# Softmax attention: the two products with V of a head group at one step instead of two

## The diff under test

The second key tile of a group is multiplied with V at the same step as the first, PV_LAG = 5 steps behind the group's first step, instead of two steps later. The copy of bank 6 and its transposition come one step earlier. The number of matmuls and the buffers are the same.

```diff
-        PV_LAG, KEEP_LAG, TURN_LAG = 5, 8, 9
+        PV_LAG, KEEP_LAG, TURN_LAG = 5, 7, 8
...
                     uses = stream[t]
                     for n, kind, x in uses[:1]:
                         fill[kind](n, x)
-                    for j in range(2):
-                        g = group_at(t, PV_LAG + 2 * j)
-                        if g is not None:
+                    g = group_at(t, PV_LAG)
+                    if g is not None:
+                        for j in range(2):
                             times_v(g, j)
                     for n, kind, x in uses[1:]:
                         fill[kind](n, x)
```

## What the kernel has to compute

```python
x1 = layernorm(x, ln1_g, ln1_b)
q = (x1 @ wq).reshape(B, S, NH, dh)
k = (x1 @ wk).reshape(B, S, NH, dh)
v = (x1 @ wv).reshape(B, S, NH, dh)
scores = jnp.einsum('bqhd,bkhd->bhqk', q, k) * dh ** (-0.5)
p = jax.nn.softmax(scores, axis=-1)
attn_out = jnp.einsum('bhqk,bkhd->bqhd', p, v).reshape(B, S, H) @ wo
```

## Baseline

| | |
|---|---|
| time, median of 3 (lowest to highest) | 1351.04 us (1350.74 to 1353.31) |
| span of the profiled execution | 1351.3 us |
| first and last start of L1394 (products with V) | 622.9 us, 990.0 us |
| 720 to 760 us: busy PE, DVE, ACT, POOL | 40.00, 36.32, 27.29, 2.17 us |
| 720 to 760 us: granted clock of TensorE | 1.00 |
| 560 to 900 us: ScalarE L1326 waited for TensorE L1381 | 114.9 us, 87 times |
| 560 to 900 us: weight load of L1362 waited for VectorE L1239 | 107.1 us, 162 times, longest 0.8 us |
| 560 to 900 us: VectorE L1239 waited for TensorE L1362 | 24.3 us, 75 times |

### One profiled run, no edit

One profiled execution on the slowest core, in us unless ns is written; L12 is line 12 of the kernel. 1 busy time (PEld: TensorE's weight loads), 2 busy tenths in 40 slices (PEclk: granted clock), 3 DMA queues, 4 the chain that ended last, 5 costly groups with the idle time before them and its releaser, 6 DMA issues. The chain is left out here.

```text
span 1351.3 us, 17067 instructions
## 1 busy us (share of the span) xinstructions
PE 958.5 (71%) x5303; PEld 573.3 (42%) x5303; DVE 809.7 (60%) x2388; ACT 555.5 (41%) x961; POOL 367.5 (27%) x407
## 2 busy tenths in 40 slices
PE   2488317993989735379999999999964201999970
PEld 1264305772577633212333333333243201989870
DVE  3354972268644468268998989999447830433345
ACT  1233214133421107305666666676643101765540
POOL 7731420411422142320000000000002774443550
PEclk9999997697578877758999999999895555999995
DMA  2100021003700001950033033110017100898706
GB/s 57 53 26 0 0 96 51 1 1 113 340 0 1 1 8 48 172 109 2 1 49 48 2 49 48 29 22 2 2 28 272 32 17 23 261 291 263 221 17 190
DMA packets 75056, 99.53 MB, mean 74 GB/s; under 512 B 14463, under 2 KB 48496, under 8 KB 73930
## 3 DMA queue, kind: packets, MB, share of 16 engines
q1 hardware_dynamic: 66218, 87.71, 23.9%
q0 software_dynamic: 6624, 8.44, 2.2%
q10 hardware_dynamic: 2112, 2.10, 0.5%
HBM read 72.67 MB, written 30.74 MB: 77 GB/s over the span
## 5 line engine op out<-in xcount | busy, mean ns | idle before, releaser
L1239 DVE TENSOR_REDUCE att_maxes<-psum 128x1 f32<-128x512 f32 x512 | 324.8, 684 | 32.9 <-PE psum L1362 29.2
L1326 ACT ACTIVATE att_probs<-psum 128x1024 f32<-128x1024 f32 x256 | 248.4, 1021 | 141.9 <-PE psum L1381 140.0
L1362 PE MATMUL psum<-att_k,att_q 96*128 96x512 bf16 x512 | 186.9, 404 | 10.2 <-DVE att_vv L1233 9.8
L1381 PE MATMUL psum<-att_q,att_k 99*128 99x512 bf16 x512 | 154.8, 386 | 1.2 <-DMA att_q<-max_dram 0.9
L1394 PE MATMUL psum<-att_probs,att_vv 128*32 128x512 f32 x1024 | 137.1, 608 | 0.6 <-ACT att_probs L1326 0.6
L1846 ACT ACTIVATE moe_he<-psum,rt_b 128x256 f32<-128x256 f32 x256 | 102.1, 475 | 60.0 <-PE psum L1866 59.6
L1362 PEld LDWEIGHTS psum<-att_k,att_q 96*128 96x128 bf16 x512 | 49.8, 98 | 178.7 <-DVE att_maxes L1239 126.0
L1790 POOL DMA_INDIRECT y_dram<-moe_ye,moe_dest x79 | 81.0, 1025 | 108.6 <-issue 64.6
L1212 POOL TENSOR_SCALAR att_neg_max<-att_row_max 128x16 f32<-128x16 f32 x16 | 4.1, 254 | 349.0 <-DVE att_row_max L1246 349.0
L1866 PE MATMUL psum<-moe_xe_t,rt_w 128*128 128x128 f32 (+1 forms) x512 | 83.4, 307 | 3.4 <-DVE moe_xe_t L1817 2.9
L1824 DVE TENSOR_TENSOR moe_ye<-psum,rt_b 128x256 f32<-128x256 f32 x64 | 27.2, 424 | 97.8 <-PE psum L1872 87.6
(11 more groups left out here) (294 smaller groups left out, 1657.6 us busy)
## 6 DMA issues: line engine op xcount, KB each, us to landing
rt_w<-in_moe_w SPq DMA_DIRECT2D x128, 256.0 KB, 4.6
buf_dram<-xa SPq DMA_DIRECT2D x4, 2048.0 KB, 15.5
terms_dram<-att_terms SPq DMA_DIRECT2D x16, 384.0 KB, 5.6
att_q<-terms_dram SPq DMA_DIRECT2D x48, 128.0 KB, 4.5
att_k<-terms_dram SPq DMA_DIRECT2D x48, 128.0 KB, 7.3
ffn_tv_w<-in_tv_w SPq DMA_DIRECT2D x2, 2048.0 KB
y_dram<-xa SPq DMA_DIRECT2D x2, 2048.0 KB, 25.8
rt_b<-in_moe_b SPq DMA_DIRECT2D x64, 64.0 KB, 5.1
```

Source lines behind the costliest of these rows:

```text
L1239: dve.reduce_max(maxes[:, w % 2, i % MAXES:i % MAXES + 1], spare_bank(n)[:], AXX).then_inc(bank_freed, 1)
L1326: act.activation(probs[:, t % P_SLOTS, :], pair, ACT.Exp, scale=DH ** -0.5).then_inc(exp_done, 1)
L1362: pe.matmul(take_bank(n)[:], q6[0:ROWS, slot, h, qt * P:(qt + 1) * P], k6[0:ROWS, slot, h, half * GC:(half + 1) * GC], start=True, stop=Tr ...
L1381: last = pe.matmul(k.ps[t % 2 * 2 + j][:], k6[0:ROWS + 3, slot, h, kt * P:(kt + 1) * P], q6[0:ROWS + 3, slot, h, qh * GC:(qh + 1) * GC], s ...
```

## On the chip

Change in run time: +2.2%.

The changed kernel takes 1381.59 us (median of 5 runs, 1378.7 to 1384.0) against 1352.24 us (5 runs, 1350.74 to 1353.99) for the kernel before: a ratio of 1.0216, 95% interval 1.0197 to 1.0235. It is slower by 29.3 us. The profiled execution has a span of 1382.1 us against 1351.3 us; of these 30.8 us, 3.0 lie ahead of the first first-pass matmul (591.6 us against 588.6 us), where the code is the same; across the profiled kernels of this study that start lies between 588.2 and 591.6 us. From there to the start of the last product with V it is 429.0 us against 401.4 us: 27.6 us more.

What follows compares the result with a forecast made beforehand. TensorE was taken to bound the kernel at 5.66 us per four steps, VectorE close behind at 5.07 us. +17 us over 58 groups, about +2 us in the tail and 1 us given back led to 1369 us, between 1358 and 1381.

Steps and rivals of the forecast that it cites:

- TensorE sets the pace before, VectorE is close behind: In the stream before the change, TensorE needs 5.66 us for four steps; VectorE's eight maxima need 5.07 us, 0.634 us each.
- The second set costs TensorE 0.9 to 1.1 us, so at most 0.2 us are saved in four steps: Products with V on TensorE: one set costs 1.10 us; two in a row share one entry and exit, saving at most 0.2 us.
- VectorE starves 0.83 to 1.03 us in four steps: At the three first-pass banks: VectorE has 1.90 us of maxima in store, but the next scores take 2.73 to 2.93 us.
- The group then takes 5.9 to 6.1 us, likeliest +0.29 us: Four steps of the stream take 5.9 to 6.1 us against 5.66 us: +0.24 to +0.44 us, likeliest 0.29 us.
- 58 groups like this one make +17 us: Over the stream with maxima, the likeliest loss of 0.29 us recurs in (512 - 44) / 8 = 58 groups: +17 us.
- The tail without maxima adds 2 us and the shorter lag gives back 1: Behind the last maxima, ScalarE starves likewise, about +2 us; the shorter lag gives back 1 us.
- The way to the other side: the store covers the block: Stored maxima, normalisation among them, cover the V block; only the 0.2 us saving counts, 58 times: 1339 us; chance of faster 0.09.

## Looking back

### Why the prediction was right in its mechanism and too small in its sum

The prediction said 1369 us (1358 to 1381), slower with a chance of 0.86; measured were 1381.59 us against 1352.24 us, +29.3 us where +18 was forecast.

In what follows, a group is four steps of the stream, a set is the products with V of one key tile, and the double block is the two sets of a group that now stand behind each other on TensorE. A part is 16 steps, four groups. The tail is the stretch from the last row maxima to the last product with V, which has no first pass.

The main cause is that VectorE runs out of scores to reduce. The first pass has three PSUM banks. During the double block VectorE works off what lies there and then stands still for 0.93 us, once in four steps; afterwards its own pace, 4.93 us for eight maxima, sets the group, and 4.93 + 0.93 is the 5.85 us that a group now takes instead of 5.66 us. What shows it: with each row maximum taken over half the columns, and nothing else altered, the changed kernel took 1346.6 us instead of 1381.59 us, 3.9 us from the same kernel with the two sets apart (1342.67 us). In the body of the stream the loss is gone altogether: fourteen parts were 22.0 us longer with the sets together than apart when the maxima were full, and 3.4 us shorter when they were half. ScalarE's own wait behind the block (1.80 us with full maxima, 1.76 us with halves) stayed, so it is not what cost the time in the body. That a fourth bank would have helped was not run.

- *TensorE sets the pace before, VectorE is close behind.* Right. Halving the maxima with the sets two steps apart shortened 16 steps of the stream only from 23.47 to 23.40 us.
- *The second set costs TensorE 0.9 to 1.1 us, so at most 0.2 us are saved in four steps.* Nearly: it costs 0.86 us, and 0.24 us are saved. The saving shows once VectorE is quick, where a group takes 5.49 us, 0.17 us less than before.
- *VectorE starves 0.83 to 1.03 us in four steps.* Right: 0.93 us. That it fell on the middle is partly luck, as both sides of the sum came out smaller: when the matmul ahead of the double block starts, VectorE has 1.67 us of work left (1.80 by the prediction), and its next score is there 2.17 + 0.42 = 2.59 us later (2.63 to 2.83 by the prediction).
- *The group then takes 5.9 to 6.1 us, likeliest +0.29 us.* Too much for a plain group, which takes 5.85 us (+0.19). The prediction used 0.634 us for each maximum, total busy time by count; eight in a row take 4.93 us, not 5.07. At +0.19 us the prediction's own 58 groups would have made 11 us, not 17: this error hid about 6 us of the next one.
- *58 groups like this one make +17 us.* This is the step that failed. The groups aren't alike, and the term left out is the work that VectorE does besides maxima, with the banks that this work needs. A part went from 23.47 to 25.09 us, +1.6 us; four times 0.19 us is 0.8 of it. The rest lies in two of its four groups. The one with the transposed output takes 0.92 us more than a plain group, as VectorE's 0.89 us for normalising stand in a row with its maxima and 1.03 us of starving follow all the same. The one with the transposed row maxima takes 0.76 us more: VectorE needs 5.39 us instead of 4.93 for its maxima and the row maxima's own steps, and then starves 1.22 us instead of 0.93. Together 1.7 us a part, and 0.8 us before, when TensorE set the pace and only its own work for the transpositions counted. Fourteen parts lost 22.0 us (351.5 us against 329.5 us), of which 14 x 4 x 0.19 = 10.6 us are the term that the prediction had; the stretch between the first two row maxima lost 1.4 us more.
- *The tail without maxima adds 2 us and the shorter lag gives back 1.* Too small: from the last row maxima to the start of the last V product it is 33.65 us instead of 29.5 us, +4.1 us where 1 was forecast. Four groups in the tail lose 0.82 to 0.86 us each; the rest lies ahead of them, where TensorE's granted clock was 0.50 for some 7 us in both kernels. There TensorE waits for ScalarE's exponentials to free their banks, and ScalarE for scores behind the double block: timeline after, then before, of groups without maxima that hold the copy of the output.

```profile
999.20 1.92 PE L1394 MATMUL psum<-att_probs,att_vv 128*32 128x512 f32 x16
...
1001.70 1.02 ACT L1326 ACTIVATE att_probs<-psum 128x1024 f32<-128x1024 f32 x1 [1.25 <-PE psum L1381]
...
1004.72 1.92 PE L1394 MATMUL psum<-att_probs,att_vv 128*32 128x512 f32 x16
```

```profile
971.97 1.06 PE L1394 MATMUL psum<-att_probs,att_vv 128*32 128x512 f32 x8
...
973.61 1.94 ACT L1326 ACTIVATE att_probs<-psum 128x1024 f32<-128x1024 f32 x2 [0.27 <-PE psum L1381]
...
976.67 1.07 PE L1394 MATMUL psum<-att_probs,att_vv 128*32 128x512 f32 x8
```

  ScalarE waits 1.25 us behind the double block, 0.27 us behind a single one, and such a group takes 5.52 us instead of 4.70 us. With half maxima the tail of the changed kernel is as long (33.8 us), so VectorE plays no part in it.
- *The way to the other side: the store covers the block.* It did not happen. The normalisation, which this rival took for work in store, came on top.

The sum of what was found for the profiled executions: 22.0 us in fourteen parts, 1.4 us in the stretch between the first two row maxima at GpSimd (23.6 us against 22.2 us) and 4.1 us in the tail, 27.5 of the 27.6 us. That the two special groups owe their length to VectorE's extra work is read from their rows and was not tested by a run. With the output's transposition put behind the block the kernel took 1380.46 us, so its place ahead of the block is not the cause. With the row maxima's transposition one step later, where TensorE no longer waits for GpSimd, it took 1384.63 us; but there the transposition stands right ahead of the double block and takes a bank of the store, so what TensorE's 0.53 us of waiting cost in the changed kernel stays open. By the rows it made TensorE late for the block, and the starving 0.29 us longer.

### What to carry to other kernels

In this kernel, bundling work on the busiest engine would have paid only if the engine that it feeds could have lived on what was in store, the scores that lay ready in the banks, while the bundle ran. That can be counted beforehand: (banks) x (time of the consumer for one) against hand-over + bundle + time to the next result; here 3 x 0.62 us (before the change four maxima in a row took 2.54 us, so they began 0.62 us apart) against 0.1 + 2.17 + 0.42 = 2.7 us. The consumer had less slack in a group (5.66 - 4.93 = 0.73 us) than it then starved (0.93 us), so it set the pace from then on, and all its other work had to be added too, not only the gap. With half maxima its slack (5.49 us less 0.42 + 1.62 + 1.29 us of maxima, 2.16 us) was larger than its gap of 1.75 us, and the gap cost nothing. Both counts come from this kernel alone.

### What the runs showed that was not expected

Consecutive maxima on VectorE overlap. One takes 0.68 us (median of 512), but eight in a row take 4.93 us, so they begin (4.93 - 0.68) / 7 = 0.607 us apart. The Trainium skill, page "VectorE: DVE Perf Modes", section "The TRN2 errata — SBUF-src ops pay a fixed extra latency per instruction", gives 120 cycles plus one for each element at 0.96 GHz for a PSUM source; an estimate from it is 0.658 us for 512 columns. The trace shows 0.68 us for one and 0.607 us for one more in a row; where they differ the trace decides, and in the changed kernel it is the 0.607 us that sets the length of a group.

A single step less between the two sets cost 11.8 us the first time and 17.2 us the second: 1352.6 us two steps apart, 1364.4 us one step apart, 1381.6 us together.

In the profiled executions of the two kernels with half maxima TensorE stood still for the same time ahead of the tail (2.24 us with the sets apart, 2.25 us together), after which its granted clock stayed at 1.00 in the one and fell to 0.50 for 7 us in the other.
